# First attention: the blocks of 128 and 256 keys as one unit, 96 alike steps, and scores handed over by pairs of heads

## The chip, the cores and the metric

The kernel runs on one core of a Trainium2 chip. The metric is the device time of one execution in microseconds (us). The core's engines are TensorE (PE in the profile, its weight loads PEld), VectorE (DVE), ScalarE (ACT), GpSimd (POOL) and SyncE (SP), which issues the transfers. Each has its own queue and takes its instructions in order; semaphores join them.

## The reference

Two layers of attention and feed-forward on 4 x 512 rows of 512 values, each with a residual and a layer norm. The change is in the first attention alone: 32 heads of 16 values on 8 key heads, rotary positions, a causal mask, and for each row of scores only the 128 largest are kept ahead of the softmax.

```python
draft = jnp.einsum('bhqd,bhkd->bhqk', qr, kr)
draft = draft + jnp.where(causal_future, neg, 0.0)
num_remain = max(min(Sq, 128), Sq - int(Sq * 0.9))          # 128
_, draft_indices = jax.lax.top_k(draft, num_remain)
mask = jnp.full((B, H, Sq, Sq), neg).at[b, h, s, draft_indices].set(0.0)
mask = jnp.where(causal_future, neg, mask)
attn = softmax(qr @ kr / sqrt(HD) + mask)
out = (attn @ v) @ Wo.T
```

## The kernel before

`attend_layer0` takes 32 groups (4 batches x 8 key heads, `R0` = 4 heads each). A group's 512 rows are four blocks of 128 queries, `qt` = 0 to 3, which see L = 128, 256, 384 or 512 keys. A block is a **unit**, and every engine's loop runs one **step** for each unit: 128 steps, eight (two groups) to a turn of the hardware loop (`UNITS` = 8), and eight more ahead of it, in which the pipeline fills (`AHEAD` = 8). In step u an engine works on several units, each a fixed number ahead: `has(stage, n)` calls `stage` for unit u + n. The order within a step is written out in each engine's `step`.

What becomes of a unit, with the offset at which each engine does it:

- `scores` (TensorE, 8 ahead, L638, L641): q times k into `ps_s`, one bank for each head and no second buffer, then the mask on the diagonal.
- `statistics` (DVE, 8): the negated maximum `nmax` (L706) and the moments of the scores left of the diagonal block (L709, not for `qt` = 0).
- `exponentials` (ACT, 7, L905). Only then may TensorE write the next unit's scores.
- `first_guess` (POOL, 7, L844 to L857): a threshold `thr` from the moments.
- Four counts of the exponentials above the threshold, `count_scores(0)` to `(3)` (ACT, 6 down to 3 ahead, L923); after each POOL moves the threshold (`move`, `correct`, L866 to L875). A POOL step has one move for the units 3 and 4 ahead (`moved_near`) and one for those 5 and 6 ahead (`moved_far`). A count waits for the move of the step before.
- `below` (DVE, 2, L721, L726): the exact count and the values under the threshold. It waits for `moved_near` of the step before.
- `select` (DVE, 2, L737 to L757): the largest values below (MAX8, L740) make up what is missing to 128. Rows in which that may not do are added up by TensorE (`sum_unsure`, 1, L684).
- `finish` (DVE, 1, L790): reads that sum into a register and branches; a head with such rows goes through `select_again` (L768 to L780).
- `turn`, `probs_out`, `attend`, `output` (0): a chunk of 128 keys is transposed on TensorE (L658), copied by ACT (L936) and multiplied by v (L674), through two banks; ACT copies the result out (L943).

A unit with `qt` = 0 keeps all its keys: it has no moments, threshold, counts, selection or finish. SP loads q and k of a group into one of two slots (L613, L614).

Of the kernel before, what the change touches and what calls it, by code (L numbers as in the profile page):

```python
# [6 lines left out]
ALU = mybir.AluOpType  # L7
# [9 lines left out]
P = 128  # L17
# [468 lines left out]
def attend_layer0(nc, a, ident, ident16, v_all, qT_dram, kT_dram, o_all, rsum):  # L486
# [5 lines left out]

    PAIRS = NB * G0
    UNITS = 2 * TT
    TURNS = PAIRS // 2
    CHUNKS = TT * (TT + 1) // 2
    ROUNDS = KEEP // TOP  # L500
    SEARCHED = 2 * (TT - 1)
    SLOTS = UNITS
    AHEAD = 8
    with ExitStack() as ctx:
# [5 lines left out]

        exps = [m.sbuf(f"exps{u}", [P, R0, (u % TT + 1) * P]) for u in range(UNITS)]

        probs = [m.sbuf(f"probs{u}", [P, R0, (u % TT + 1) * P]) if u % TT else None for u in range(UNITS)]
# [6 lines left out]
        nmax = m.sbuf("nmax", [P, SLOTS, R0])  # L520
# [53 lines left out]
        def chunk(ii, u, kb):  # L574

            local = (u // TT) * CHUNKS + (u % TT) * (u % TT + 1) // 2 + kb
            return local % 2, ii * CHUNKS + local // 2

        def searched(ii, u):

            return ii * SEARCHED + (u // TT) * (TT - 1) + u % TT - 1

        def turns(eng, step):

            def run(ii, u, last):
                def has(stage, ahead):
                    v = u + ahead
                    if v < 0 or (last and v >= UNITS):  # L590
                        return
                    if v >= UNITS:
                        stage(ii + 1, v - UNITS)
                    else:
                        stage(ii, v)
                step(has)

            for u in range(-AHEAD, 0):
                run(0, u, False)
            with eng.Fori(0, TURNS - 1) as ii:  # L600
                for u in range(UNITS):
                    run(ii, u, False)
            for u in range(UNITS):
                run(TURNS - 1, u, True)

        @block.sync
        def _(sp):
# [10 lines left out]
            with sp.Fori(1, TURNS) as ii:  # L618
                for s in range(2):

                    sp.wait_ge(scored, (ii - 1) * UNITS + (s + 1) * TT)
                    load(ii * 2 + s, s)

        @block.tensor
        def _(pe):
# [3 lines left out]
            def scores(ii, u):  # L629
                s, qt = u // TT, u % TT  # L630
                n = ii * UNITS + u
                L = (qt + 1) * P
                if qt == 0:
                    pe.wait_ge(heads_in[s], 16 * (R0 // 2 + 1) * (ii + 1))
                pe.wait_ge(exped, after(n))
                for j in range(R0):
                    rows = slice(j % 2 * (P // 2), (j % 2 + 1) * (P // 2))
                    nc.tensor.matmul(ps_s[:, j, 0:L], qT[rows, s, j // 2, qt * P:(qt + 1) * P],  # L638
                                     kT[rows, s, 0:L], start=True, stop=False)
                for j in range(R0):  # L640
                    last = nc.tensor.matmul(ps_s[:, j, L - P:L], ident16[:], mask[:], start=False, stop=True)  # L641
                last.then_inc(scored, 1)

            def turn(kb):

                def stage(ii, u):
                    if kb > u % TT:
                        return
                    bank, c = chunk(ii, u, kb)

                    rows = exps[u] if u % TT == 0 else probs[u]
                    if kb == 0 and u % TT == 0:
                        pe.wait_ge(exped, after(ii * UNITS + u + 1))
                    elif kb == 0:
                        pe.wait_ge(kept, searched(ii, u) + 1)
# [7 lines left out]
            def attend(kb):  # L663

                def stage(ii, u):
                    qt, i = u % TT, ii * 2 + u // TT
                    if kb > qt:
                        return
                    bank, c = chunk(ii, u, kb)
                    if kb == 0:  # L670
                        pe.wait_ge(scaled, after(ii * UNITS + u))
                    pe.wait_ge(pT_out[bank], after(c + 1))
                    for j in range(R0):
                        last = nc.tensor.matmul(ps_o[:, j * HD0:(j + 1) * HD0], pT[:, bank, j * P:(j + 1) * P],  # L674
                                                v_all[:, i, kb, :], start=(kb == 0 and j == 0),
# [4 lines left out]
            def sum_unsure(ii, u):  # L680
                if u % TT == 0:
                    return
                pe.wait_ge(rated, searched(ii, u) + 1)
# [3 lines left out]
            def step(has):  # L687
# [3 lines left out]
                has(scores, 8)  # L691
# [10 lines left out]
        def _(dve):  # L702
            def statistics(ii, u):
                slot, qt, n = u % SLOTS, u % TT, ii * UNITS + u
                dve.wait_ge(scored, n + 1)
                last = nc.vector.tensor_reduce(nmax[:, slot, :], ps_s[:, :, 0:(qt + 1) * P], AX.X, ALU.max, negate=True)  # L706
                for j in range(R0 if qt >= 1 else 0):

                    last = nc.vector.bn_stats(stats[:, slot, j, :], ps_s[:, j, 0:qt * P])  # L709
                last.then_inc(stated, 1)  # L710

            def below(ii, u):
                slot, qt, n = u % SLOTS, u % TT, ii * UNITS + u
                L = (qt + 1) * P
                if qt == 0:
                    return
                dve.sem_clear(step_done)
                wait_apart(dve, exped, after(n + 1), passed)
                dve.wait_ge(moved_near, ii * UNITS + u + 1)
                for j in range(R0):  # L720
                    last = nc.vector.tensor_scalar(junk[:, j, 0:L], exps[slot][:, j, 0:L], thr[:, slot, j:j + 1], None,  # L721
                                                   ALU.is_ge, ALU.add, accum_out=exact[:, j:j + 1])
                last.then_inc(step_done, 1)
                for j in range(R0):
                    row = exps[slot][:, j, 0:L]
                    last = nc.vector.scalar_tensor_tensor(out=probs[slot][:, j, 0:L], in0=row,  # L726
                                                          scalar=thr[:, slot, j:j + 1],
# [3 lines left out]
            def select(ii, u):  # L731
                slot, qt, i = u % SLOTS, u % TT, ii * 2 + u // TT
                L = (qt + 1) * P
                if qt == 0:
                    return
# [3 lines left out]
                for j in range(R0):  # L739
                    nc.vector.max(top[:, j, 1:TOP + 1], probs[slot][:, j, 0:L])  # L740
# [14 lines left out]
                for j in range(R0):  # L755
                    row = exps[slot][:, j, 0:L]
                    last = nc.vector.scalar_tensor_tensor(out=probs[slot][:, j, 0:L], in0=row,  # L757
# [4 lines left out]
            def select_again(i, slot, L, j):  # L762

                row = exps[slot][:, bass.ds(j, 1), 0:L]
# [5 lines left out]
                with dve.Fori(0, ROUNDS):  # L770
# [6 lines left out]
                nc.vector.tensor_tensor(probs[slot][:, bass.ds(j, 1), 0:L], row, rest, ALU.subtract)\  # L777
                    .then_inc(again_done, 1)
                dve.wait_ge(again_done, 1)
                nc.vector.tensor_reduce(rsum[:, i, slot % TT, bass.ds(j, 1)], probs[slot][:, bass.ds(j, 1), 0:L], AX.X, ALU.add)\  # L780
                    .then_inc(again_done, 1)
                dve.wait_ge(again_done, 2)

            def finish(ii, u):
                slot, qt, i = u % SLOTS, u % TT, ii * 2 + u // TT
                if qt == 0:
                    return
                wait_apart(dve, selected, searched(ii, u) + 1, passed)
                wait_apart(dve, unsure_summed, searched(ii, u) + 1, passed)
                nc.vector.tensor_copy(unsure_int[:], ps_f[0:1, 0:R0 + 1]).then_inc(flagged, 1)  # L790
                wait_apart(dve, flagged, searched(ii, u) + 1, passed)
                rows = dve.value_load(unsure_int[0:1, R0:R0 + 1])
                with dve.If(rows > 0):
                    with dve.Fori(0, R0) as j:
                        rows_of_head = dve.value_load(unsure_int[0:1, bass.ds(j, 1)])
                        with dve.If(rows_of_head > 0):
                            select_again(i, slot, (qt + 1) * P, j)
                dve.sem_inc(kept, 1)  # L798

            def step(has):  # L800
# [3 lines left out]
                has(statistics, 8)  # L804
# [5 lines left out]
        def _(pool):  # L810
# [8 lines left out]
            for slot in range(SLOTS):  # L819
                t.memset(surplus[:, slot, :], (slot % TT + 1) * P - 2 * TARGET).then_inc(consts_ready, 1)  # L820
# [14 lines left out]
            def first_guess(ii, u):  # L835
                slot, qt = u % SLOTS, u % TT
                if qt == 0:
                    return
                wait_apart(pool, stated, ii * UNITS + u + 1, pool_passed)
                st = stats[:, slot, :, :]  # L840
                settle = chain()
                var, dev, shift, sd = (tmp[:, slot, x, :] for x in range(4))

                t.memset(error[:, (u + 1) % 2, slot, :], 0.0)  # L844
                t.tensor_tensor(dev, st[:, :, 1], st[:, :, 4], ALU.subtract)
                t.tensor_tensor(var, st[:, :, 2], st[:, :, 5], ALU.add)
                settle(t.tensor_tensor(shift, st[:, :, 1], st[:, :, 4], ALU.add))
                t.tensor_tensor(dev, dev, dev, ALU.mult)
                t.tensor_scalar(shift, shift, 0.5, None, ALU.mult)
                settle(t.tensor_scalar(var, var, 4.0 / (qt * P), None, ALU.mult))  # L850
                t.tensor_tensor(shift, shift, nmax[:, slot, :], ALU.add)
                settle(t.tensor_tensor(var, var, dev, ALU.add))
                settle(t.tensor_tensor(sd, var, half[:], ALU.pow))
                t.tensor_scalar(slope[:, slot, :], sd, guess[:, qt, 1:2], None, ALU.mult)
# [1085 lines left out]
```

## Time and profile before

| | |
|---|---|
| median of 3 runs | 3982.89 us (3979.93 to 3984.78) |
| profiled execution | 3985.49 us |
| its span, first to last instruction | 3983.7 us |
| TensorE matmul / weight load busy | 3105.8 / 2404.6 us (78% / 60%) |
| DVE busy | 2101.4 us (53%) |
| ACT busy | 1865.0 us (47%) |
| POOL busy | 1253.4 us (31%) |

The shares are means over stages with different limits. The first attention lies at about 178 to 1909 us of the span; the stages behind it, where TensorE is busiest, are not touched by the change.

### The profile page before, as it was taken

Reading aid. Unit: us, or ns where it says so; the run is one execution under the profiler, and the core shown is the slowest. Engines: PE = TensorE matmul, PEld = TensorE weight load, DVE = VectorE, ACT = ScalarE, POOL = GpSimd, SP = SyncE. Lnnn points to the kernel's source line nnn. Section 1 sums busy time; section 2 is a strip of 40 time slices with the busy share of each in tenths; the row PEclk is TensorE's granted clock in tenths of the full one; section 3 lists DMA queues with packets and bytes.
Section 4 is the critical chain, followed back from the end, with each engine's and each line's share of the span. In section 5 each row is a group of like instructions: output and inputs, shape, how many; then the busy total and the mean of one; then the engine's idle time right before and its main releaser. Section 6 shows DMA issues by size and latency. Waiting matters only on the chain. (4 is left out here: it accounts for less than half of the span.)

```text
span 3983.7 us, 51329 instructions
## 1 busy us (share of the span) xinstructions
PE 3105.8 (78%) x14329; PEld 2404.6 (60%) x14329; DVE 2101.4 (53%) x5097; ACT 1865.0 (47%) x4928; POOL 1253.4 (31%) x4037
## 2 busy tenths in 40 slices
PE   7646665566666664666689999899999999999977
PEld 5435554455555553555444444488888888888843
DVE  3367777777777776777651111244343443434345
ACT  3488886688888886886020010232322323223211
POOL 1266665566666664664010000010110101101000
PEclk9855555555555555555589999999999999999988
DMA  6500000000000000000210000000000000000000
GB/s 174 164 17 17 17 17 9 17 17 17 17 17 17 17 17 8 17 9 1 87 53 0 0 0 0 32 16 27 11 16 26 11 16 26 11 16 11 0 28 27
DMA packets 84916, 99.01 MB, mean 25 GB/s; under 512 B 4932, under 2 KB 62664, under 8 KB 82144
## 3 DMA queue, kind: packets, MB, share of 16 engines
q1 hardware_dynamic: 84708, 97.11, 7.6%
q14 instruction: 184, 1.51, 0.1%
q8 instruction: 24, 0.39, 0.0%
HBM read 67.73 MB, written 29.36 MB: 24 GB/s over the span
## 5 line engine op out<-in xcount | busy, mean ns | idle before, releaser
L923 ACT ACTIVATE a_junk_act<-a_exps,a_thr 128x256 bf16<-128x256 f32 (+2 forms) x1536 | 922.7, 613 | 35.7 <-POOL a_thr L875 35.6
L674 PEld LDWEIGHTS a_ps_o<-v_all,a_pT 128*128 128x128 f32 x2560 | 575.7, 333 | 16.0 <-issue 13.1
L674 PE MATMUL a_ps_o<-v_all,a_pT 128*128 (+1 forms) x2560 | 570.2, 367 | 10.2 <-ACT a_pT L936 10.2
L1541 POOL TENSOR_TENSOR a_probs<-a_probs,a_rinv 128x1024 f32<-128x1024 f32 x64 | 121.5, 1899 | 1117.7 <-DVE a_rinv L1567 1117.7
L638 PE MATMUL a_ps_s<-a_kT,a_qT 64*128 64x384 f32 (+3 forms) x512 | 118.9, 562 | 443.0 <-ACT a_exps L905 429.3
L638 PEld LDWEIGHTS a_ps_s<-a_kT,a_qT 64*128 64x128 f32 x512 | 64.3, 308 | 493.0 <-ACT a_exps L905 472.2
L905 ACT ACTIVATE a_exps<-a_ps_s,a_nmax 128x384 f32<-128x384 f32 (+3 forms) x512 | 235.8, 527 | 263.8 <-DVE a_stats L709 162.5
L721 DVE TENSOR_SCALAR_CACHE_REDUCE a_junk<-a_exps,a_thr 128x384 uint8<-128x384 f32 (+2 forms) x384 | 212.4, 610 | 243.4 <-POOL a_thr L875 243.4
L1364 PE MATMUL a_ps_p<-a_xT_high,a_w_low 128*128 128x512 f32 (+1 forms) x768 | 316.7, 412 | 6.9 <-DVE a_w_low L1552 6.9
L658 PE MATMUL a_ps_t<-ident_sb,a_probs 128*128 128x128 f32 x1152 | 293.4, 428 | 27.9 <-DVEq L798 27.9
L923 ACT ACTIVATION_READ_ACCUMULATOR a_junk_act<-a_exps,a_thr 128x1 f32 x1536 | 306.3, 199 | 0.0
L1367 PE MATMUL a_ps_p<-a_xT_high,a_w_high 128*128 128x512 f32 (+1 forms) x768 | 301.2, 392 | 0.0
L1480 ACT ACTIVATE a_probs<-a_probs 128x1024 f32<-128x1024 f32 x64 | 67.9, 1061 | 497.6 <-DVE a_probs L1560 497.6
L1365 PE MATMUL a_ps_p<-a_xT_low,a_w_high 128*128 128x512 f32 (+1 forms) x768 | 300.5, 391 | 0.0
L1593 DVE TENSOR_TENSOR x_all<-a_ps_y,x_all 128x512 f32<-128x512 f32 (+1 forms) x128 | 88.6, 692 | 379.9 <-PE a_ps_y L1446 379.9
L706 DVE TENSOR_REDUCE a_nmax<-a_ps_s 128x4 f32<-128x512 f32 (+3 forms) x128 | 190.2, 1486 | 142.6 <-PE a_ps_s L641 139.4
L658 PEld LDWEIGHTS a_ps_t<-ident_sb,a_probs 128*128 128x128 f32 x1152 | 243.2, 242 | 30.4 <-DVEq L798 28.0
L936 ACT ACTIVATE a_pT<-a_ps_t 128x512 f32<-128x512 f32 x320 | 181.6, 604 | 93.9 <-PE a_ps_t L658 93.7
L1572 DVE TENSOR_TENSOR a_oT_low<-a_ps,a_oT_high 128x512 fp32r<-128x512 f32 x128 | 82.5, 687 | 267.8 <-ACT a_oT_high L1490 267.8
L757 DVE SCALAR_TENSOR_TENSOR a_probs<-a_exps,a_bound 128x384 f32<-128x384 f32 (+2 forms) x384 | 215.4, 615 | 0.0
L726 DVE SCALAR_TENSOR_TENSOR a_probs<-a_exps,a_thr 128x384 f32<-128x384 f32 (+2 forms) x384 | 211.4, 612 | 0.0
L1442 PE MATMUL a_ps_y<-a_wo_high,a_oT_low 128*128 128x512 f32 x512 | 199.9, 390 | 2.5 <-DVE a_oT_low L1572 2.5
(217 smaller groups left out, 6401.7 us busy)
## 6 DMA issues: line engine op xcount, KB each, us to landing
qT_scratch<-p_turned SPq DMA_DIRECT2D x32, 512.0 KB, 3.5
a_qT<-qT_scratch SPq DMA_DIRECT2D x64, 256.0 KB, 2.7
a_loaded<-in_w1T SPq DMA_DIRECT2D x8, 1536.0 KB, 6.3
kT_scratch<-p_turned SPq DMA_DIRECT2D x16, 512.0 KB, 4.7
a_kT<-kT_scratch SPq DMA_DIRECT2D x32, 256.0 KB, 3.5
a_loaded<-in_wo1T SPq DMA_DIRECT2D x8, 1024.0 KB, 4.8
xT_all<-in_qw_gu SPq DMA_DIRECT2D x4, 1376.0 KB, 5.7
p_xT<-in_xT SPq DMA_DIRECT2D x16, 256.0 KB, 2.7
```

What stands on the lines that cost most here:

```text
L658: last = nc.tensor.transpose(ps_t[:, bank, j * P:(j + 1) * P], rows[:, j, kb * P:(kb + 1) * P], ident[:])
L674: last = nc.tensor.matmul(ps_o[:, j * HD0:(j + 1) * HD0], pT[:, bank, j * P:(j + 1) * P], v_all[:, i, kb, :], start=(kb == 0 and j == 0), ...
L706: last = nc.vector.tensor_reduce(nmax[:, slot, :], ps_s[:, :, 0:(qt + 1) * P], AX.X, ALU.max, negate=True)
L721: last = nc.vector.tensor_scalar(junk[:, j, 0:L], exps[slot][:, j, 0:L], thr[:, slot, j:j + 1], None, ALU.is_ge, ALU.add, accum_out=exact[ ...
L726: last = nc.vector.scalar_tensor_tensor(out=probs[slot][:, j, 0:L], in0=row, scalar=thr[:, slot, j:j + 1], in1=row, op0=ALU.is_lt, op1=ALU ...
L757: last = nc.vector.scalar_tensor_tensor(out=probs[slot][:, j, 0:L], in0=row, scalar=bound[:, j, 1:2], in1=row, op0=ALU.is_gt, op1=ALU.mult ...
L905: last = nc.scalar.activation(exps[slot][:, j, 0:L], ps_s[:, j, 0:L], ACT.Exp, bias=nmax[:, slot, j:j + 1], **sums)
L923: last = nc.scalar.activation(junk_act[:, c, j, 0:L], exps[slot][:, j, 0:L], ACT.Sign, bias=thr[:, slot, j:j + 1], scale=-1.0, accum_out=c ...
L1364: nc.tensor.matmul(ps_p[:, n % 2, :], w_low[:, k, cols], xT_high[:, k, b, :], start=(k == 0), stop=False)
L1365: nc.tensor.matmul(ps_p[:, n % 2, :], w_high[:, k, cols], xT_low[:, k, b, :], start=False, stop=False)
L1367: last = nc.tensor.matmul(ps_p[:, n % 2, :], w_high[:, k, cols], xT_high[:, k, b, :], start=False, stop=(k == KC - 1))
L1442: nc.tensor.matmul(ps_y[:, t % 2, :], oT_low[:, j, rows], wo_high[:, j, :], start=(j == 0), stop=False)
```

## The change

The blocks of 128 and 256 keys of a group become one unit; those of 384 and 512 stay units of their own. A group has three units (`KINDS`), four groups make a turn (`UNITS` = 12, eight turns): 96 steps, and each of them searches one block. In the merged unit the 128 keys lie at columns 0 to 127 of a head's bank and the 256 at 128 to 383; it has two maxima, eight exponentials, three chunks and one output copy of both blocks. The counts, the selection and the finish are those of its 256-key block.

`scores`, `exponentials`, `first_guess` and the counts each lie one step further ahead (9, 8, 8, and 7 to 4), `below`, `select`, `finish` and the chunks where they lay. So `below` waits for a move that is one step older. A POOL step still makes one far and one near move, always for two units, whose slots may be the last and the first.

`scored`, `stated` and `exped` count halves of a unit: TensorE writes the scores of heads 0 and 1 when the exponentials of the unit before for these heads are done, then those of heads 2 and 3; DVE starts on a unit when both are there; ACT starts the exponentials of a pair when that pair's moments are there. `exps` has 12 slots, `probs` 6. The core of the diff:

```diff
-    UNITS = 2 * TT
-    TURNS = PAIRS // 2
-    AHEAD = 8
+    KINDS = 3
+    GROUPS = NB * G0
+    IN_TURN = 4
+    UNITS = KINDS * IN_TURN
+    TURNS = GROUPS // IN_TURN
+    KEPT = 2 * KINDS
+    AHEAD = 9
+    PARTS = ([(0, 0), (1, P)], [(2, 0)], [(3, 0)])
+    CHUNKS = ([(0, 0), (1, 0), (1, 1)], [(2, kb) for kb in range(3)], [(3, kb) for kb in range(4)])
...
             def scores(ii, u):
-                pe.wait_ge(exped, after(n))
-                for j in range(R0):
...
+                for h in range(2):
+                    pe.wait_ge(exped, after(n * 2 + h - 1))
+                    for j in (2 * h, 2 * h + 1):
+                        rows = slice(j % 2 * (P // 2), (j % 2 + 1) * (P // 2))
+                        for qt, col in PARTS[u % KINDS]:
+                            L = (qt + 1) * P
+                            nc.tensor.matmul(ps_s[:, j, col:col + L], qT[rows, s, j // 2, qt * P:(qt + 1) * P],
+                                             kT[rows, s, 0:L], start=(col == 0), stop=False, skip_group_check=True)
...
+                    last.then_inc(scored, 1)
...
-                has(scores, 8)
+                has(scores, 9)
...
             def statistics(ii, u):
-                dve.wait_ge(scored, n + 1)
+                dve.wait_ge(scored, 2 * n + 2)
+                for x, (qt, col) in enumerate(PARTS[u % KINDS]):
+                    nc.vector.tensor_reduce(nmax[:, u, x, :], ps_s[:, :, col:col + (qt + 1) * P], AX.X, ALU.max, negate=True)
+                qt, col, _ = searched(u)
+                for j in range(R0):
+                    last = nc.vector.bn_stats(stats[:, u, j, :], ps_s[:, j, col:col + qt * P])
+                    if j % 2 == 1:
+                        last.then_inc(stated, 1)
...
             def below(ii, u):
-                dve.wait_ge(moved_near, ii * UNITS + u + 1)
+                dve.wait_ge(moved_near, n + 2)
...
-                has(statistics, 8)
+                has(statistics, 9)
...
-                has(first_guess, 7)
-                has(move(3, moved_near), 3)
-                has(move(1, moved_far), 5)
+                has(first_guess(u % 2), 8)
+                move(3, moved_near, at, u % 2)
+                move(1, moved_far, at, u % 2)
...
             def exponentials(ii, u):
-                act.wait_ge(stated, n + 1)
+                for h in range(2):
+                    act.wait_ge(stated, 2 * n + h + 1)
+                    for j in (2 * h, 2 * h + 1):
+                        for x, (qt, col) in enumerate(PARTS[u % KINDS]):
+                            L = (qt + 1) * P
+                            sums = {"accum_out": rsum[:, i, 0, j:j + 1]} if qt == 0 else {}
+                            last = nc.scalar.activation(exps[u][:, j, col:col + L], ps_s[:, j, col:col + L], ACT.Exp,
+                                                        bias=nmax[:, u, x, j:j + 1], **sums)
+                    last.then_inc(exped, 1)
...
-                has(exponentials, 7)
+                has(exponentials, 8)
                 has(probs_out(0), 0)
                 has(probs_out(1), 0)
-                has(count_scores(3), 3)
+                has(count_above(3), 4)
                 has(probs_out(2), 0)
-                has(count_scores(2), 4)
+                has(count_above(2), 5)
                 has(probs_out(3), 0)
-                has(count_scores(1), 5)
-                has(count_scores(0), 6)
+                has(count_above(1), 6)
+                has(count_above(0), 7)
                 has(output, 0)
```

## Rows read from the trace of the kernel before

**Rows 1.** The page's forty slices: busy tenths of TensorE, of ACT, and granted clock

```profile
PE   7646665566666664666689999899999999999977
...
ACT  3488886688888886886020010232322323223211
...
PEclk9855555555555555555589999999999999999988
```

**Rows 2.** Timeline of DVE (start, us, line, operation), 256-key maxima; then instructions on L768

```profile
619.92 1.21 DVE L706 TENSOR_REDUCE a_nmax<-a_ps_s 128x4 f32<-128x1024 f32 x1
...
670.97 1.22 DVE L706 TENSOR_REDUCE a_nmax<-a_ps_s 128x4 f32<-128x1024 f32 x1
...
750.59 1.21 DVE L706 TENSOR_REDUCE a_nmax<-a_ps_s 128x4 f32<-128x1024 f32 x1
...
L768 DVE COPY a_left<-a_exps x2: 295/388/481, 674.4 to 1548.7; 128x512 f32 x1, 128x256 f32 x1
```

**Rows 3.** Timelines of all engines and of ACT: first scores, last output

```profile
178.03 0.69 PE L638 MATMUL a_ps_s<-a_kT,a_qT 64*128 64x128 f32 x4 [13.64 <-DMA a_kT<-kT_scratch]
...
1908.35 0.22 ACT L943 ACTIVATE x_all<-a_ps_o 128x64 f32<-128x64 f32 x1 [2.63 <-PE a_ps_o L674]
```

**Rows 4.** Windows: length, busy us and count of PE, PEld, DVE, ACT, POOL; clock; DMA

```profile
803.67:854.77 51.10, 32.20 (x158) 28.70 (x158) 38.00 (x113) 41.64 (x131) 34.27 (x123) 0.50 0.05 16
```

**Rows 5.** Timeline of ACT in that period; in brackets the idle time and its releaser

```profile
803.67 1.57 ACT L905 ACTIVATE a_exps<-a_ps_s,a_nmax 128x256 f32<-128x256 f32 x4 [3.47 <-DVE a_stats L709]
805.12 1.10 ACT L936 ACTIVATE a_pT<-a_ps_t 128x512 f32<-128x512 f32 x2
806.07 0.54 ACT L923 ACTIVATE a_junk_act<-a_exps,a_thr 128x256 bf16<-128x256 f32 x1
...
809.44 0.60 ACT L936 ACTIVATE a_pT<-a_ps_t 128x512 f32<-128x512 f32 x1 [1.28 <-PE a_ps_t L658]
809.94 0.60 ACT L923 ACTIVATE a_junk_act<-a_exps,a_thr 128x384 bf16<-128x384 f32 x1
...
812.33 0.71 ACT L923 ACTIVATE a_junk_act<-a_exps,a_thr 128x512 bf16<-128x512 f32 x1
...
815.15 0.20 ACT L943 ACTIVATE x_all<-a_ps_o 128x64 f32 x1
...
821.71 0.60 ACT L936 ACTIVATE a_pT<-a_ps_t 128x512 f32<-128x512 f32 x1 [1.14 <-PE a_ps_t L658]
...
843.09 0.51 ACT L923 ACTIVATE a_junk_act<-a_exps,a_thr 128x256 bf16<-128x256 f32 x1 [1.19 <-POOL a_thr L875]
...
845.07 0.60 ACT L923 ACTIVATE a_junk_act<-a_exps,a_thr 128x384 bf16<-128x384 f32 x1
...
854.77 1.57 ACT L905 ACTIVATE a_exps<-a_ps_s,a_nmax 128x256 f32<-128x256 f32 x4 [4.29 <-DVE a_stats L709]
```

**Rows 6.** Timeline of DVE in that period

```profile
833.54 0.17 DVE L737 TENSOR_SCALAR a_missing<-a_exact 128x4 f32<-128x4 f32 x1 [1.13 <-issue]
...
840.36 0.75 DVE L721 TENSOR_SCALAR_CACHE_REDUCE a_junk<-a_exps,a_thr 128x512 uint8<-128x512 f32 x1 [1.09 <-POOL a_thr L875]
...
853.86 0.88 DVE L709 BATCH_NORM_STATS2 a_stats<-a_ps_s 128x6 f32<-128x128 f32 x4
```

**Rows 7.** Timeline of POOL: where moves begin, where a first guess begins

```profile
825.38 0.20 POOL L866 TENSOR_TENSOR a_error<-a_count,a_surplus 128x8 f32<-128x8 f32 x1 [1.75 <-ACT a_junk_act L923]
...
830.76 0.10 POOL L844 MEMSET a_error<- 128x4 f32 x1
...
836.68 0.42 POOL L866 TENSOR_TENSOR a_error<-a_count,a_surplus 128x4 f32<-128x4 f32 x1
```

**Rows 8.** Timeline of PE: scores, then the first product with v

```profile
805.30 1.01 PE L638 MATMUL a_ps_s<-a_kT,a_qT 64*128 64x384 f32 x4 [4.17 <-ACT a_exps L905]
...
806.64 1.83 PE L674 MATMUL a_ps_o<-v_all,a_pT 128*128 x8
```

**Rows 9.** Timeline of ACT in the next group

```profile
881.59 2.42 ACT L905 ACTIVATE a_exps<-a_ps_s,a_nmax 128x512 f32<-128x512 f32 x4 [2.51 <-issue]
```

## Prediction of the time after the change

> **What bounds the kernel now.** The page's forty slices come first: from the third slice to the nineteenth ACT is busy six to eight tenths with a granted TensorE clock of half, and TensorE is not full there either [rows 1]. That stretch is the first attention. No engine is full in it, so the bound is a chain, and the next view must show the period. The row of the maximum over 256 keys comes once for each group (batch, kv head); two of them lie 51.05 us apart [rows 2]. Before is a clockwork: 32 groups of four steps, 12.8 us a step. Twice an interval is longer (79.62 against 51.05, so 28.6 us more), because a block was selected again by the slow path, which ran two times in all [rows 2]; I take 29 for each, 58 together. The block's first scores start at 178.0 and its last output ends at 1908.6 [rows 3], 1730.6 us. Of this 32 x 51.06 = 1633.9 is the clockwork, 58 the two repeats, and 38.7 what filling and draining add.
>
> In one period ACT is busy 41.64 of 51.10 us, DVE 38.00, POOL 34.27, TensorE 32.20 at half clock [rows 4]. Which chain makes 51.1 out of these? I follow the idle times back. ACT's longest gap is 4.29 us before the exponentials of a 256-key block, ended by DVE's statistics [rows 5], which end at 854.7 [rows 6]. DVE had run without a gap that matters from 840.36, when it stopped waiting for POOL's threshold [rows 6]. POOL had worked on it with no pause from 825.38: move, move, first guess, move, 15.0 us until DVE starts [rows 7]. At 825.38 POOL had waited for ACT's count, and ACT had run from 803.67 without waiting for DVE [rows 5]. So the period is ACT from 803.67 and POOL's start, 21.7, POOL 15.0, DVE 14.3, hand-over 0.1: together 51.1. It covers four steps, and one of them, that of the 128-key block, brings DVE nothing to select: it only lets the chain wait.
>
> **The change, part by part.** Merging the blocks of 128 and 256 keys takes away one of four steps. The arithmetic stays: the same exponentials, counts, selections and ten chunks for a group. What goes is one output copy (0.20 [rows 5]; the merged one is wider) and two of eight threshold moves on POOL.
>
> *The chain after.* `below` now waits for a move one step older. The same walk (one ACT step, the next without its last two counts, POOL's four blocks, a DVE step) is, with the step of 14.4 worked out below, 14.4 + (14.4 - 2 x 2.4) + 0.4 + 15 + 15 = 54.4 us, but spans five steps instead of four, 10.9 us a step. Even without the extra step it would be 13.6. Either is less than what one step of ACT costs (below), so this chain no longer decides, and the next bound is an engine's own work.
>
> *ACT's work.* 41.64 less 0.1 to 0.2 is 41.5 us a group, since the instructions are the same [rows 4]. What remains of its waits? Those for DVE and POOL go, as the margin just worked out allows. Those for the third transposed chunk stay: 1.28 and 1.14 us [rows 5]. Before, from the end of the exponentials at 805.12 to that chunk at 809.44 is 4.32 us, of which the scores take 1.34 (805.30 to 806.64) [rows 5, 8]. Handing scores over by pairs lets the first half run beside the second half of the exponentials, so about half of the scores remains: 0.67 for 384 keys, an estimated 0.8 for 512, and 1.1 for the merged unit (eight small products and eight masks, halved). The path is then 3.65, 3.8 and 4.1 us. ACT covers it with two copies (0.95 [rows 5]) and one count: 1.98, 2.39 or 2.82 us for 256, 384 and 512 keys [rows 5]. Which count meets which scores follows from the offsets: the merged unit's scores meet the 384-key count (wait 0.7), those of 384 keys the 512-key count (0), those of 512 the 256-key count (0.8). So 1.5 us a group instead of 2.4, and ACT needs 43.1 us a group, 14.4 a step.
>
> *DVE's work.* 38.00, plus the branch that reads whether a row is unsure: 1.13 us of idle time [rows 6], about 1 in each of three steps, 41.0 us a group. By steps: the 512-key selection runs 14.3 with its statistics [rows 6], in the new order 14.9 with the merged unit's extra maximum; of the other 26.1 I give 14.7 to the step with the 512-key statistics and 11.4 to the last, an estimate by their widths. DVE's mean is 13.7, less than ACT's 14.4. DVE runs ahead until the next scores stop it. The new wait of `statistics` for two score halves holds up what stands behind it on DVE, the next `below`; those scores are there 3 to 4 us into ACT's step (exponentials 2 to 3 us, then half a score), and DVE comes to them 8 to 12 us into its own, so the wait bites only when DVE is already 5 us or more ahead, where it costs nothing.
>
> *POOL's work.* A first guess takes 5.9 us (830.76 to 836.68), two moves 5.4 (825.38 to 830.76), so 11.3 a step; with moves stretched as the one from 836.68 to DVE's start at 840.36 (3.7 [rows 6, 7]) 13.3. It fits under 14.4, with one step of slack for `below`.
>
> *The loop's turn.* One row that costs nothing today must be paid. In the step that begins a turn of the loop (its exponentials are those of the last, a 512-key unit) ACT waits 2.51 us for "issue" ahead of its exponentials [rows 9], and the period is 51.05 all the same, since the chain then stands with POOL and DVE. Once ACT is the bound that cover is gone. Turns drop from sixteen to eight with seven jumps back: 7 x 2.5 = 17.5 us; between nothing and this lies the cost, and I take it whole, as ACT has no other idle time to hide it.
> The Trainium skill, "Runtime: NRT & Kernel Launch", section "Instruction fetch mechanics", says that straight code is fetched ahead and that a taken branch out of the fetched window stalls the engine; the row agrees with the second half. By the first half, twelve unrolled steps instead of eight would add nothing within a turn.
>
> *The longer pipeline.* Nine steps ahead instead of eight, of 14.4 instead of 12.8 us: 38.7 x (9 x 14.4) / (8 x 12.77) = 49 us, 10 more. SP only issues three loads a group as before; the two slots still have about a group's time each, and they land in a few us, so I put nothing on them. The larger buffers and the changed slices carry no instruction.
>
> *The sum.* 32 x 43.1 = 1379, plus 58, 49 and 17.5: 1503.5 against 1730.6, so 227 us less. From the profiled execution, 3985.5 (span 3983.7), this gives 3758.5. The median of the three runs is 2.6 lower, 3982.9, so I predict 3756.
>
> **The rivals.**
> *ACT and DVE hold each other.* Exponentials open ACT's step and statistics close DVE's. If DVE never gets ahead, each step costs the longer of the two: 14.9, 14.4, 14.7, with hand-overs 45.0 a group. For: both engines need nearly the same time, 43.1 and 41.0. Against: the scores are early by 5 us. Time: 32 x 45.0 + 58 + 51 + 17.5 = 1566.5, so 3819.
>
> *TensorE's clock rises.* It is granted at half, the lower of its two levels, throughout the stretch [rows 1, 4]. TensorE's share here rises from 0.63 to about 0.75. At the full clock the 1.5 us of waits go: 41.5 a group, 3704. For: the first and the last two slices show a granted clock of 0.9 and 0.8 with TensorE busy seven tenths. Against: every slice of the stretch, at four to six tenths, shows half, and TensorE still idles in each step until the exponentials are done.
>
> *POOL becomes the bound: slower.* POOL's small operations stretch beside some of DVE's: 0.42 where 0.20 is usual [rows 7]. If DVE, denser by 43/51, stretches most of them, a move takes twice its 2.7. Slower than today begins where a POOL step passes 51.1 / 3 = 17.0 us, that is 5.9 + 2 x 5.6. At moves of 5.9 it is 17.7 a step, 53.1 a group: 32 x 53.1 + 58 + 60 = 1817, so 4069. Against: the rows have a stretched move at 3.7, far from 5.6.
> The Trainium skill, "SBUF — State Buffer", section "Who interferes with whom", says that a DVE instruction with two SBUF inputs and a GpSimd instruction that reads SBUF block each other whole, the later one waiting. The stretched rows agree; the two-input passes of `below` and `select` are as many a group as before, only denser, so the rule speaks against the change by its direction and gives no doubling.
>
> *The change does not do what it says.* If the extra step of slack is not there, the chain is 13.6 a step as worked out above, and the forecast stands; if merging did not help, four steps' chain in three would still be under 43. So this rival has hardly a time of its own.
>
> **How the numbers follow.** The forecast has 0.60 (its own range 3735, with the loop's turn hidden and some luck, to 3790), mutual holding 0.16, the clock 0.10, POOL 0.05, and 0.09 is left for waits that I haven't seen, half of it between 3835 and 3975 and the rest either side of no change. The range 3695 to 3835 takes in the first three. A measurement of this kernel tells some 0.2%, 8 us, from no change. Faster by more: 0.60 + 0.16 + 0.10 + 0.05 = 0.91; within: 0.02; slower: POOL and the rest, 0.07.
>
> **What would show it.** The maximum over 512 keys should come every 42 to 44 us in the steady stretch. ACT should have only gaps of under 1 us for TensorE's chunk and one of about 2.5 in four groups; its waits for DVE's statistics should be nearly gone, and DVE's waits for POOL's threshold too. DVE should now wait for scores. If the exponentials still wait for statistics in each step, mutual holding is right; if ACT's counts wait for POOL, the POOL rival; a granted clock above half shows the clock one. The forecast is wrong if ACT's busy time in a group grows beyond 42, for then the merged unit's alternating pieces cost more than the separate ones.

## The result, and the profile after

| | before | after |
|---|---|---|
| median | 3982.43 us | 3715.22 us |
| profiled execution, its span | 3985.49, 3983.7 us | 3715.39, 3713.6 us |
| ACT / DVE / POOL busy | 1865.0 / 2101.4 / 1253.4 us | 1850.3 / 2092.0 / 1185.2 us |

The ratio is 0.9328, with a 95% interval of 0.9312 to 0.9344: 267 us less. Predicted were 3756 us and a range of 3695 to 3835; the time lies in the range, and the gain is 40 us larger than forecast.

The slices of the page show the stretch shorter and fuller: in the first attention ACT now stands at nine tenths in most slices, TensorE at seven, and the granted clock is half as before [rows 1], the lower of its two levels.

```profile
PE   7737775777777767777999998999999999999977
...
ACT  3499997899999979931100102232323222232211
...
PEclk9855555555555555556999999999999999999988
```

The timeline of DVE has the period. The maximum over 512 keys comes every 42.98 us where it was every 51.05 [rows 2]. One of the two repeats of a selection lies behind 591.98; the two intervals after it are only 40.2.

```profile
591.98 2.29 DVE L714 TENSOR_REDUCE a_nmax<-a_ps_s 128x4 f32<-128x2048 f32 x1 [0.37 <-PE a_ps_s L647]
...
668.97 2.29 DVE L714 TENSOR_REDUCE a_nmax<-a_ps_s 128x4 f32<-128x2048 f32 x1
...
709.14 2.29 DVE L714 TENSOR_REDUCE a_nmax<-a_ps_s 128x4 f32<-128x2048 f32 x1
749.33 2.29 DVE L714 TENSOR_REDUCE a_nmax<-a_ps_s 128x4 f32<-128x2048 f32 x1
...
877.45 2.29 DVE L714 TENSOR_REDUCE a_nmax<-a_ps_s 128x4 f32<-128x2048 f32 x1 [0.38 <-PE a_ps_s L647]
...
920.43 2.29 DVE L714 TENSOR_REDUCE a_nmax<-a_ps_s 128x4 f32<-128x2048 f32 x1 [0.38 <-PE a_ps_s L647]
```

The window of one period (columns as in [rows 4]) and ACT's timeline in it (as [rows 5], the copies of the third chunk on L945) close the sum: ACT is busy 41.10 of 42.98 us, and its two gaps, 1.04 and 0.84, make up the other 1.88. In this period the exponentials (L914) wait for nothing, and no count waits for POOL. The only waits of the exponentials for DVE's statistics between 300 and 1530 us are four behind the two repeats, shown further down.

```profile
877.45:920.43 42.98, 32.71 (x160) 28.64 (x159) 37.67 (x112) 41.10 (x132) 32.58 (x102) 0.50 0.06 19
```

```profile
880.09 0.60 ACT L945 ACTIVATE a_pT<-a_ps_t 128x512 f32<-128x512 f32 x1 [1.04 <-PE a_ps_t L665]
...
888.34 2.39 ACT L914 ACTIVATE a_exps<-a_ps_s,a_nmax 128x512 f32<-128x512 f32 x4
...
894.93 0.60 ACT L945 ACTIVATE a_pT<-a_ps_t 128x512 f32<-128x512 f32 x1 [0.84 <-PE a_ps_t L665]
...
909.35 0.60 ACT L945 ACTIVATE a_pT<-a_ps_t 128x512 f32<-128x512 f32 x1
```

DVE's timeline shows whom it now waits for: TensorE's scores (2.29 us here), as an engine does that is ahead. Its waits for POOL [rows 6] are gone.

```profile
906.79 1.76 DVE L714 TENSOR_REDUCE a_nmax<-a_ps_s 128x4 f32<-128x1536 f32 x1 [2.29 <-PE a_ps_s L647]
```

The block's first scores and last output answer to [rows 3]: 1642.1 - 177.3 = 1464.8 us against 1730.6.

```profile
177.29 0.80 PE L642 MATMUL a_ps_s<-a_kT,a_qT 64*128 64x128 f32 x4 [13.03 <-DMA a_kT<-kT_scratch]
...
1641.88 0.22 ACT L953 ACTIVATE x_all<-a_ps_o 128x64 f32<-128x64 f32 x1 [2.63 <-PE a_ps_o L683]
```

### The profile page after: what moved, and what is told of

Same layout as the page of the kernel before. It is cut to its first block and busy times, and to the rows that moved or that the text cites. A ratio compares the mean times of both kernels' runs of the same rounds, so it can differ in the third digit from the quotient of the medians.

```text
span 3713.6 us, 50037 instructions
## 1 busy us (share of the span) xinstructions
PE 3120.2 (84%) x14297; PEld 2402.3 (65%) x14329; DVE 2092.0 (56%) x5097; ACT 1850.3 (50%) x4896; POOL 1185.2 (32%) x3421
## 5 line engine op out<-in xcount | busy, mean ns | idle before, releaser
L683 PE MATMUL a_ps_o<-v_all,a_pT 128*128 (+1 forms) x2560 | 561.5, 366 | 11.4 <-ACT a_pT L945 11.4
L642 PE MATMUL a_ps_s<-a_kT,a_qT 64*128 64x384 f32 (+3 forms) x512 | 146.1, 617 | 372.1 <-ACT a_exps L914 359.1
L914 ACT ACTIVATE a_exps<-a_ps_s,a_nmax 128x128 f32<-128x128 f32 (+3 forms) x512 | 233.9, 525 | 70.4 <-DVE a_stats L718 70.4
L945 ACT ACTIVATE a_pT<-a_ps_t 128x512 f32<-128x512 f32 x320 | 180.6, 600 | 73.5 <-PE a_ps_t L665 73.4
```

The costliest lines, as they stand in the source:

```text
L642: nc.tensor.matmul(ps_s[:, j, col:col + L], qT[rows, s, j // 2, qt * P:(qt + 1) * P], kT[rows, s, 0:L], start=(col == 0), stop=False, skip ...
L683: last = nc.tensor.matmul(ps_o[:, col + j * HD0:col + (j + 1) * HD0], pT[:, bank, j * P:(j + 1) * P], v_all[:, i, kb, :], start=(x == 0 an ...
L914: last = nc.scalar.activation(exps[u][:, j, col:col + L], ps_s[:, j, col:col + L], ACT.Exp, bias=nmax[:, u, x, j:j + 1], **sums)
```

## The experiments

| run | what it is | median, us |
|---|---|---|
| (before) | | 3982 to 3983 |
| four_units_one_step | before, one more step | 3876.7 |
| four_units_early_sum | that, the sum of unsure rows earlier | 3837.5 |
| merge_only | merged units alone | 3821.6 |
| whole_units | after, whole units handed over | 3804.6 |
| eight_ahead | after, without the additional step | 3732.5 |
| (after) | | 3715.2 |
| late_copy | after, third copy behind the second count | 3683.1 |
| jump_drained | after, ACT waits for its last count ahead of the loop's jump | 3733.2 |
| mid_drained | after, the same wait in mid-turn | 3716.1 |
| after_no_repeat | after, without the slow selection | 3666.4 |
| before_no_repeat | before, without the slow selection | 3925.0 |

**Scores in whole units.**

```diff
-                    pe.wait_ge(exped, after(n * 2 + h - 1))
+                    pe.wait_ge(exped, after(n * 2))
...
-                    act.wait_ge(stated, 2 * n + h + 1)
+                    act.wait_ge(stated, 2 * n + 2)
```

> The changed kernel with scores handed over in whole units again (TensorE waits for all exponentials of the unit before, ACT for all moments). Theory A (ACT bounds, and its only waits are for the third chunk behind the scores): half of the scores, 0.7 to 1.2 us, comes back on that path in each step; the waits grow from 1.88 to about 4.3 us a group, the period from 42.98 to about 45.4, the time to about 3792 us. Rival B (the pairs hide nothing, DVE or POOL would be the bound anyway): period and time as in the changed kernel, about 3715 us.

Measured: 3804.6 us (95% interval of the ratio to before 0.9537 to 0.9569), 89 more than after, and a period of 46.02 us. ACT now waits for the third chunk in all three steps of a group:

```profile
970.78 0.60 ACT L945 ACTIVATE a_pT<-a_ps_t 128x512 f32<-128x512 f32 x1 [1.98 <-PE a_ps_t L665]
...
986.77 0.60 ACT L945 ACTIVATE a_pT<-a_ps_t 128x512 f32<-128x512 f32 x1 [1.98 <-PE a_ps_t L665]
...
1002.15 0.60 ACT L945 ACTIVATE a_pT<-a_ps_t 128x512 f32<-128x512 f32 x1 [0.83 <-PE a_ps_t L665]
```

1.98 + 1.98 + 0.83 = 4.79 against 1.04 + 0.84 + 0 = 1.88: 2.9 of the 3.04 us a group. Theory A's mechanism holds and rival B falls; the pairs are worth more than expected (period 45.4, time 3792).

**Without the additional step.** All stages ahead of the selection lie one step nearer: the scores 8 ahead instead of 9, the exponentials 7 instead of 8, the four counts 6 to 3 instead of 7 to 4.

> The changed kernel without the additional step: all stages ahead of the selection one step nearer (scores 8, exponentials 7, counts 6 to 3), so that the selection waits for the move of the step before, as in the kernel before. Theory A: the chain ACT, POOL, DVE is at most 54.4 us over four steps, 13.6 a step, less than ACT's 14.33; the period stays at 43.0 and the time within 3705 to 3730 us (one step less to fill, less lead for DVE). Rival C (the additional step is what freed the chain): DVE waits for POOL's threshold in each step and the period goes to 45 us or more, 3780 us or more.

Measured: 3732.5 us (0.9356 to 0.9388), 17 more than after, 2 over the expected end. The period is 43.1 in the mean: ACT bounds still. DVE does wait for POOL's threshold here, 49 times between 300 and 1530 us, 63.5 us in all and up to 3.0 at once, where after has no such wait; in return it no longer waits for scores (49.7 us after), so the waits come out of its lead. What that costs is seen where DVE falls behind. ACT's waits for DVE's statistics, nearly all from the two repeats, are 60.5 us here (the first line) and 47.3 after (the second; both from the view of waits, 300 to 1530 us; total, times, longest):

```profile
ACT a_exps L914 <- DVE a_stats L718: 60.5, 4, 34.1
```

```profile
ACT a_exps L914 <- DVE a_stats L718: 47.3, 4, 26.1
```

13 of the 17 us are this. So the additional step gives DVE room to run ahead, and the lead pays when a repeat comes. Rival C falls: DVE's waits are there, but the period stays below its 45 us.

**Merged units alone.** Both edits above together.

> Both taken back: merged units alone, whole-unit hand-over and no additional step. Theory A: as with whole units alone, period about 45.4 us, time about 3790 us, so that the merging carries about 190 of the 267 us. Rival C: the chain decides as in the kernel before, period 48 to 51 us, time 3880 to 3980 us.

Measured: 3821.6 us (0.9580 to 0.9612), period 46.0, as in whole_units. The time is 32 us over Theory A's 3790 and far below rival C's 3880: what merging carries is 161 us, not 190. Put on in the order merging, step, pairs, the parts carry 161, 17 and 89 of the 267 us. These shares hang on the order: the step alone, put on first, carries 106, as the next run shows, and merging behind it 72.

**The additional step alone.** The kernel before, sixteen units a turn, each early stage one step further ahead.

```diff
-                has(scores, 8)
+                has(scores, 9)
...
-                has(exponentials, 7)
+                has(exponentials, 8)
```

> The kernel before with its four units a group and whole hand-over, only the additional step (all stages ahead of the selection one step further ahead, sixteen units a turn so that the buffers last). Theory A: the chain that set 51.1 us now spans five steps, 40.9 us a group, so ACT bounds here too: busy 41.6 plus 2.4 us of waits for chunks, period 44 to 45 us, time 3750 to 3790 us. Rival D (merging is needed, as the step that searches nothing is what stalls the chain): the period stays above 48 us, time above 3880 us.

Measured: 3876.7 us (0.9717 to 0.9750), period 47.3 to 48.2. Theory A missed by 87 us or more; rival D's bounds are just missed too. The engines' own work did not become the bound. DVE's and ACT's timelines show one period, from one set of 384-key exponentials to the next, and DVE's long wait in it:

```profile
989.66 0.15 DVE L792 CAST a_unsure_int<-a_ps_f 1x5 int32<-1x5 f32 x1 [3.54 <-PE a_ps_f L686]
```

```profile
965.68 2.00 ACT L907 ACTIVATE a_exps<-a_ps_s,a_nmax 128x384 f32<-128x384 f32 x4 [1.72 <-DVE a_stats L711]
...
977.47 2.40 ACT L907 ACTIVATE a_exps<-a_ps_s,a_nmax 128x512 f32<-128x512 f32 x4
...
1013.33 2.00 ACT L907 ACTIVATE a_exps<-a_ps_s,a_nmax 128x384 f32<-128x384 f32 x4 [2.07 <-DVE a_stats L711]
```

Read as a chain: ACT from 965.68 to the end of the next exponentials at 979.9 (14.2); TensorE from there through the four chunks of the 512-key unit to the sum at 989.5 (9.6); DVE from the cast at 989.66 through two steps to the next such exponentials at 1013.33 (23.7); hand-over 0.1. Together 47.65, this period's length. The chain runs through steps of different loads, handed over at fixed offsets.

**The sum of unsure rows earlier.** On TensorE, in that kernel:

```diff
-                has(sum_unsure, 1)
...
                 has(turn(3), 0)
+                has(sum_unsure, 2)
```

> The run of four units with the additional step, and one line moved on TensorE: the sum of unsure rows of a block is done one step earlier, ahead of the last two products with v of the 512-key unit, instead of behind them. Theory H (the 47.3 us of that run are a chain that crosses the uneven steps: ACT 14.1, TensorE's tail of the 512-key unit 9.6, DVE 23.3, and DVE's finish waits 3.5 us for the sum behind that tail): the 3.5 us wait goes, the period falls by 1.5 to 3.5 us to 44 to 46, the time from 3877 to 3770 to 3830 us. Rival I (the wait only fills time that DVE would lose to another wait, for scores or thresholds): period 47 us and time 3860 us or more.

Measured: 3837.5 us (0.9616 to 0.9649), 39 less; the period falls to 46.0 (47.8 to 48.2 in the group with the loop's turn). DVE's wait has gone from 3.54 to 0.31:

```profile
972.38 0.15 DVE L792 CAST a_unsure_int<-a_ps_f 1x5 int32<-1x5 f32 x1 [0.31 <-PE a_ps_f L686]
```

Theory H's mechanism holds, but of the 3.5 us only 1.4 to 1.5 come back in three of four groups and about nothing in the group with the loop's turn, so the time is 8 us over the expected range. ACT then bounds, with 4.5 us of waits, among them one for POOL:

```profile
958.02 0.60 ACT L938 ACTIVATE a_pT<-a_ps_t 128x512 f32<-128x512 f32 x1 [1.06 <-PE a_ps_t L660]
969.76 0.60 ACT L938 ACTIVATE a_pT<-a_ps_t 128x512 f32<-128x512 f32 x1 [0.18 <-PE a_ps_t L660]
972.14 0.60 ACT L938 ACTIVATE a_pT<-a_ps_t 128x512 f32<-128x512 f32 x1 [1.78 <-PE a_ps_t L660]
980.58 0.51 ACT L925 ACTIVATE a_junk_act<-a_exps,a_thr 128x256 bf16<-128x256 f32 x1 [1.50 <-POOL a_thr L877]
```

So the four unmerged units, with one step more and one stage moved, reach the period that the merged ones have while scores are handed over whole (46.0). Merging is one way past the chain, not the only one. Handing scores over by pairs was not run on four units; whether they would come to 43.0 too stays open.

**The loop's turn.** After ACT's output, at the end of a turn's last step (or, as a control, of its sixth):

```diff
                 has(output, 0)
+                if u == 11 and at(7):
+                    ii, v = at(7)
+                    act.wait_ge(counted[0], ii * UNITS + v + 1)
```

> The changed kernel with one more wait on ACT at the end of each turn: ACT's last count must be done before it jumps back. Theory E (the jump costs about 2.5 us in the instruction stream, and is hidden since ACT's queue still holds counts when its sequencer jumps): the 2.5 us come back, seven times, about 17 us more, 3732 us, with a gap of about 2.5 us ahead of the exponentials of a turn's first step. Rival F (with twelve steps a turn the jump costs nothing): as the run with the wait in mid-turn, at most 2 us more.

> The same wait at the end of the sixth step of each turn, where nothing jumps. Theories E and F alike: 0.1 to 0.3 us in each of eight turns, at most 2 us more than the changed kernel, 3715 to 3717 us.

Measured: 3733.2 us with the wait at the jump, 3716.1 with it in mid-turn: 18 us and 1 us over after. The gap is back in the timeline of ACT, ahead of the turn's first exponentials, and the view of waits has it six times in 300 to 1530 us (total, times, longest):

```profile
987.39 2.42 ACT L914 ACTIVATE a_exps<-a_ps_s,a_nmax 128x512 f32<-128x512 f32 x4 [2.66 <-issue]
```

```profile
ACT a_exps L914 <- issue: 15.9, 6, 2.8
```

Theory E holds and rival F falls. The trace has six such gaps and not seven: the loop is run seven times, the last turn stands unrolled behind it, so ACT jumps back six times. In the kernel before, one line ahead of [rows 9], the turn's last output had waited for TensorE, and that is the last instruction of a turn; that nothing was left in ACT's queue when it jumped is read from this.

```profile
878.86 0.22 ACT L943 ACTIVATE x_all<-a_ps_o 128x64 f32 x1 [0.19 <-PE a_ps_o L674]
```

The cover need not be whole. After shows no such gap at its turns, but late_copy (below), where ACT bounds as well, has one of 0.41 to 0.54 us at each of the six:

```profile
957.52 2.42 ACT L914 ACTIVATE a_exps<-a_ps_s,a_nmax 128x512 f32<-128x512 f32 x4 [0.49 <-issue]
```

**The repeats.** In both kernels the branch is read but never taken, so the two heads concerned keep the first selection.

```diff
-                with dve.If(rows > 0):
+                with dve.If(rows > 1000):
```

> The changed kernel, but the slow selection is never entered (the branch stays; the two heads that would take it keep the first selection). Theory: the two repeats cost 48 us here, less than the 58 of the kernel before, because DVE's lead of about 6 us over ACT takes up part of each; so about 3667 us. Rival: a repeat costs its whole 27 to 33 us, 61 us together, 3654 us.

> The kernel before with the slow selection never entered in the same way. Theory: 58 us less (28.6 and 29.4 by the intervals), about 3925 us.

Measured: 3666.4 and 3925.0 us, 49 and 57 less than with them, as expected; the rival's 61 falls. The same two repeats cost 8 us less after the change.

**The third copy later.**

```diff
-                has(probs_out(2), 0)
                 has(count_above(2), 5)
+                has(probs_out(2), 0)
```

> The changed kernel with one line moved on ACT: the third chunk is copied behind the second of the four counts instead of ahead of it. Theory A (ACT bounds; its only waits are the 0.84 and 1.04 us for that chunk): both waits go, the period falls from 42.98 to ACT's busy 41.1 us, the time by about 60 us to 3655 us. Rival G (DVE, which runs at 40.2 us a group where it catches up, or TensorE, whose chunks now end 2 us later, takes over): period 42 us or more, time 3690 us or more.

Measured: 3683.1 us (0.9233 to 0.9262), the fastest of the runs that keep the slow selection, 32 less than after and not 60: between Theory A's 3655 and rival G's 3690. The period did fall to 41.54, of which ACT is busy 40.99 and waits 0.55:

```profile
863.44:904.98 41.54, 33.05 (x160) 28.78 (x159) 37.87 (x113) 40.99 (x132) 32.70 (x103) 0.50 0.06 20
```

1.44 us less in each of 32 groups would be 46. Of the 31 intervals between maxima over 512 keys nine are alike in both kernels: the first four, and five that hold a repeat or follow one, where DVE catches up at 40.2. The other 22 become shorter, by 34 us in all. ACT's period is now within 1.3 us a group of DVE's free pace.

## Why the prediction was right, and where it was off

- *The bound of before.* Right: with the chain's waits gone the period fell to one engine's work.
- *ACT's period.* 43.1 forecast, 42.98 measured; busy 41.5 and 41.10, waits 1.5 (0.7, 0, 0.8) and 1.88 (0.84, 0, 1.04), in the order of steps forecast. The two errors, 0.4 each, cancel, so that the period agrees to 0.12 is in part luck. Run whole_units confirms that the pairs hide a part of the scores.
- *DVE.* 41.0 forecast; its free pace, where it catches up after a repeat, is 40.2. It ran ahead, as its wait of 2.29 us for scores shows, so mutual holding did not come.
- *The loop's turn.* This is the term that was mis-sized most: 17.5 us taken, next to nothing measured (the intervals with a turn are 43.03 to 43.07, against 42.98). The step that failed is "ACT has no other idle time to hide it". The jump needs no idle time of ACT: it is hidden by the work still queued. That the gap of [rows 9] cost nothing before, since another chain set the period, was read rightly; that it would stand once ACT is the bound was not, for it had been there only because the queue was empty. The count of the jumps was one too high as well: six, not seven.
- *The repeats.* 58 taken over unchanged, 49 measured. DVE now runs ahead of ACT; a repeat uses up that lead, and DVE wins it back at 40.2 a group. From the rows above: 76.99 - 42.98 = 34.0, less two times 2.8 and 0.9, leaves 27.5; the second, in the same way, 20.6.
- *Filling and draining.* 49 forecast by scaling, 41 left over (1464.8 - 32 x 42.98 - 48). Why is not shown: ACT has its steady waits and its 42.99 us already from 265.52 us on. The intervals of 40 to 41 between DVE's maxima there are DVE's, which gains its lead.
- These four terms (0.12 x 32 = 4, 17.5, 10, 8) make 39 of the 43 us between 3758.5 and the profiled 3715.4. The other 4 lie outside the attention, 3.6 of them behind it; why wasn't tried.
- *"Without the extra step the forecast stands"* was right for the steady stretch (43.1), and blind to the repeats.
- *What the prediction argued wrongly in general:* that a chain of 54 us over five steps leaves only the engines' own work. It did so for the alike steps here. With four unlike units the additional step alone left 47.3 to 48.2, through a chain that the prediction did not look for; with one stage moved as well it came to 46.0.
- *The clock* stayed at half with TensorE busy 0.76 of the period. *POOL* was busy 32.6 of 42.98 us, and no engine waits for it between 300 and 1530 us.
The Trainium skill, "Runtime: NRT & Kernel Launch", section "Instruction fetch mechanics", says that a taken branch out of the fetched window stalls the engine: the runs agree (2.3 to 2.8 us where ACT's queue was empty), and add that the stall shows only as far as the work still queued does not cover it.

## What to carry to other kernels

When engines hand work round in fixed steps, a step of slack removes one chain and may uncover the next: here it brought the period of the four unlike units from 51.1 us down to between 47.3 and 48.2, and the chain that was left had to be found and a stage moved. With alike steps no such chain came up, with or without the step: the period was one engine's busy time plus what it waits for inside its step. Then hand over parts of a unit where one buffer joins producer and consumer, and order the bounding engine's queue so that work without a dependence stands ahead of a copy that waits. Work out what a jump, a rare slow path or the filling costs from what stands queued or ahead at that moment, not from the gap that it showed in another balance.

## What had not been expected of the hardware

The loop's jump on ACT: 2.66 us of "issue" with ACT's queue drained, nothing to be seen with counts still in it, in the same program apart from one wait; the same wait in mid-turn cost 1 us in the whole run. And the clock: TensorE's granted clock was 0.50 in a period in which TensorE was busy 32.71 of 42.98 us, 0.76, while the last two slices of the page show 0.8 at seven tenths.
